# A decoder layer on eight cores: another issue order, a token-first layout of the queries, and the router's matmuls between those of the first two expert units

**Profiler page.** How to read it: one execution, slowest core, us unless ns; L and a number is a source line. 1 busy time by engine, 2 the same in 40 slices (tenths; PEclk the granted TensorE clock), 3 DMA queues, 4 the chain that set the end, 5 groups by cost and what they waited for, 6 DMA issues and landing times.

```text
span 128.5 us, 2758 instructions; the slowest of 8 cores (124.6 to 128.5 us)
## 1 busy us (share of the span) xinstructions
PE 113.0 (88%) x858; PEld 88.4 (69%) x858; DVE 87.9 (68%) x332; ACT 72.7 (57%) x314; POOL 42.2 (33%) x62
## 2 busy tenths in 40 slices
PE   5965995999399999997969987999799999999990
PEld 2325994998279975985736865678469788688870
DVE  5959885293342554579285899699896898828853
ACT  3043453097439459917649899499999450440520
POOL 7630800019459600008950023000200064440670
PEclk9999999757756855999996899999999999999999
DMA  3898232999940500000000000000000000011002
GB/s 102 166 314 235 64 102 60 224 185 126 258 182 8 156 0 0 5 0 0 3 0 5 0 3 0 0 5 0 0 5 5 0 0 3 1 40 46 0 0 82
DMA packets 6574, 7.66 MB, mean 60 GB/s; under 512 B 928, under 2 KB 4512, under 8 KB 6560
## 3 DMA queue, kind: packets, MB, share of 16 engines
q1 hardware_dynamic: 6560, 7.49, 23.9%
HBM read 5.91 MB, written 0.52 MB: 50 GB/s over the span
## 4 chain that ended last, share of the span: by engine, by line
PE 64%; DVE 11%; issue 8%; ACT 7%; DMA 6%; SPq 2%; DVEq 0%
PE bank L1397 14%; PE bank L1314 12%; PE bank L1219 10%; ACT e L609 6%; DMA c_in<-ctx 6%; PE bank L1326 4%; PE bank L1171 3%; PE bank L1203 3%; PE bank L1343 3%; PE bank L1352 3%; DVE bank L926 3%; PE bank L1367 2%; PE bank L1287 2%; PE bank L1383 2%; DVE stats L751 2%
## 5 line engine op out<-in xcount | busy, mean ns | idle before, releaser
L593 ACT ACTIVATE e<-bank,nmax 128x128 f32<-128x128 f32 x64 | 22.5, 391 | 15.6 <-PE bank L1326 10.6
L609 ACT ACTIVATE e<-bank,nmax 128x128 f32<-128x128 f32 x64 | 22.6, 387 | 4.2 <-DVE nmax L926 4.0
L1397 PE MATMUL bank<-w_experts,turned_h 128*128 128x512 f32 x96 | 23.5, 397 | 0.3 <-issue 0.3
L1397 PEld LDWEIGHTS bank<-w_experts,turned_h 128*128 128x128 f32 x96 | 17.6, 188 | 4.2 <-issue 0.7
L1314 PE MATMUL bank<-laid_queries,laid_keys 16*128 16x128 f32 x128 | 15.6, 437 | 3.7 <-issue 3.7
L926 DVE CUSTOM_DVE_ANT_0 bank<-bank,mask 128x128 f32<-128x128 f32 x64 | 16.5, 324 | 1.7 <-PE bank L1343 1.7
L1314 PEld LDWEIGHTS bank<-laid_queries,laid_keys 16*128 16x128 f32 x128 | 14.2, 328 | 4.9 <-issue 4.9
L855 DVE TENSOR_REDUCE nmax<-bank 128x4 f32<-128x512 f32 x16 | 10.1, 685 | 10.7 <-PE bank L1314 10.7
L463 POOL TENSOR_TENSOR y<-y,scaled 128x256 f32<-128x256 f32 x14 | 10.3, 736 | 21.6 <-DVE y L1014 17.5
L478 POOL TENSOR_TENSOR rstd<-rstd,minus_half 128x2 f32<-128x2 f32 x6 | 4.2, 700 | 39.6 <-DVE rstd L758 39.6
L593 ACT ACTIVATION_READ_ACCUMULATOR e<-bank,nmax 128x1 f32 x64 | 14.7, 230 | 0.0
(11 more groups left out here) (123 smaller groups left out, 191.0 us busy)
## 6 DMA issues: line engine op xcount, KB each, us to landing
expert_raw<-experts SPq DMA_DIRECT2D x8, 256.0 KB, 6.4
e<-w_split SPq DMA_DIRECT2D x3, 256.0 KB, 6.1
x_in<-x SPq DMA_DIRECT2D x2, 256.0 KB, 2.9
c_in<-ctx SPq DMA_DIRECT2D x2, 256.0 KB, 7.3
e_t<-w_split SPq DMA_DIRECT2D x1, 512.0 KB, 8.0
laid_keys<-keys SPq DMA_DIRECT2D x8, 64.0 KB, 4.0
laid_queries<-queries SPq DMA_DIRECT2D x8, 64.0 KB, 4.1
w_o<-w_out SPq DMA_DIRECT2D x1, 512.0 KB, 7.4
```

The lines of the kernel that those rows point to most:

```text
L593: last = nc.scalar.activation(e1[:, n % SLOTS, k, :], held(f"s{u}", g)[:, k * P:(k + 1) * P], ACT.Exp, bias=nmax1[g][:, u, k:k + 1], scale ...
L609: last = nc.scalar.activation(e2[:, n % SLOTS, k, :], held(f"c{u}", g)[:, k * P:(k + 1) * P], ACT.Exp, bias=nmax2[g][:, u, k:k + 1], scale ...
L1397: last = nc.tensor.matmul(held(f"f{f}", g), turned_h3[g][:, xp, c, b * TOK:(b + 1) * TOK], WE[:, wp, c * EX // 2 + f // PAIR, :], start=(k ...
```

**Old kernel.**

| what | value |
|---|---|
| time before, median of 3 runs | 130.49 us (129.99 to 138.87) |
| the profiled execution: its own time | 130.32 us |
| its span on the slowest core (8 cores: 124.6 to 128.5 us) | 128.5 us |
| PE (TensorE matmul) busy | 113.0 us, 88% |
| PEld (TensorE weight load) busy | 88.4 us, 69% |
| DVE (VectorE) busy | 87.9 us, 68% |
| ACT (ScalarE) busy | 72.7 us, 57% |
| POOL (GpSimd) busy | 42.2 us, 33% |
| granted TensorE clock, mean of the eight cores' 0.892 to 0.932 | in 40 slices of the span: 9999999757756855999996899999999999999999 |

**Computes.**

```python
x = x + self_attn(layernorm(x))          # 16 heads; Q, K, V are (X @ W + b).reshape(N, heads, L, dh); softmax over axis 2 (the query axis)
x = x + cross_attn(layernorm(x), ctx)    # 16 heads; scores only where |i - j| <= 64; softmax over the keys
h = layernorm(x).reshape(-1, 256)
probs = softmax(h @ router_w.T)          # 8 experts
topk_vals, topk_idx = top_k(probs, 2)
topk_w = topk_vals / (topk_vals.sum(-1) + 1e-6)
expert_out = einsum('nh,eho->eno', h, expert_weights)
out = x + sum over the two of (expert_out[topk_idx] + topk_vals) * topk_w
```

**Modification.** Four things are changed together. (1) The router's matmuls of a pair, which were a call of their own (`route`), are issued inside `run_experts` of units 0 and 1, each directly ahead of the expert matmul that has the same stationary operand; the logits are ready after unit 1. (2) The queries are stored in the same token-first order as the keys, so TensorE reads both with a step of 8 elements. (3) Keys and queries are laid half by half, and each half has its own semaphore, so the first self scores wait for the first halves alone. (4) The order of the calls is another on all engines, and so is the order of the loads and the assignment of PSUM banks: the second pair's x is loaded behind the first weights, TensorE projects k1 of the first pair ahead of the first turn of the context, VectorE splits k1's weights ahead of the second pair's layer norm, and v2 and v1 are projected later. Every computation is still done.

The diff, cut to its core (the list of banks, and the orders of GpSimd, ScalarE and much of VectorE and TensorE are left out):

```diff
--- before.py
+++ after.py
...
@@ -294,15 +294,9 @@
 
             return held(name, g)[:, c * TOK2:(c + 1) * TOK2].rearrange("p (b t) -> p b t", b=PAIR)
 
-        def halves_of(target, g, c):
-            return target[g][:].rearrange("p b h c t -> p (b h) c t")[:, :, c, :]
-
-        def by_half(name, g):
-            return held(name, g)[:, 0:TOK2].rearrange("p (q t) -> p q t", t=HALF)
-
-        def keys_by_token(g, c):
-
-            return halves_of(keys1, g, c).rearrange("p q (t e) -> p q t e", e=8)
+        def laid_order(target, g, c):
+
+            return target[g][:].rearrange("p b h c t -> p (b h) c t")[:, :, c, :].rearrange("p q (t e) -> p q t e", e=8)
 
         def by_token(name, g):
             return held(name, g)[:, 0:TOK2].rearrange("p (q e t) -> p q t e", e=8, t=8)
@@ -358,10 +352,10 @@
             def lay(name, g, natural, to):
                 wait_alone(sp, emptied[f"{name}a"], g + 1)
                 wait_alone(sp, emptied[f"{name}b"], g + 1)
-                for b in range(PAIR):
-                    for half in range(2):
+                for half in range(2):
+                    for b in range(PAIR):
                         row = (2 * b + half) * QUADRANT
-                        sp.dma_start(to[g][row:row + HD], natural[g][:, b, half]).then_inc(laid[name][g], 16)
+                        sp.dma_start(to[g][row:row + HD], natural[g][:, b, half]).then_inc(laid[name][g][half], 16)
 
             def lay_k1(g):
                 lay("k1", g, keys1, laid_keys)
@@ -375,23 +369,23 @@
                 sp.dma_start(out_g[g][:, b], y[g][:, b]).then_inc(stored, 16)
 
             load_x(0)
-            load_x(1)
             load_first(0)
             load_column_biases()
+            load_x(1)
             load_first(1)
-            load_first(2)
             load_context(0)
             load_later()
-            load_row_biases()
-            load_router()
-            load_context(1)
+            load_first(2)
             lay_k1(0)
             lay_q1(0)
+            load_row_biases()
             load_plain()
+            lay_k1(1)
+            lay_q1(1)
+            load_context(1)
             load_experts(0)
             load_experts(1)
-            lay_k1(1)
-            lay_q1(1)
+            load_router()
             load_experts(2)
             load_experts(3)
             load_out2()
...
@@ -549,10 +543,10 @@
                 nc.scalar.activation(to, source, ACT.Identity, bias=column_bias(name, 0)).then_inc(emptied[f"{name}a"], 1)
 
             def copy_k1_first(g):
-                copy_first("k1", g, keys_by_token(g, 0), by_token("k1a", g))
+                copy_first("k1", g, laid_order(keys1, g, 0), by_token("k1a", g))
 
             def copy_q1_first(g):
-                copy_first("q1", g, halves_of(queries1, g, 0), by_half("q1a", g))
+                copy_first("q1", g, laid_order(queries1, g, 0), by_token("q1a", g))
 
             def copy_q2_first(g):
                 copy_first("q2", g, queries2[g][:, :, 0, :], channels("q2a", g))
...
@@ -947,7 +941,7 @@
                 nc.vector.tensor_tensor(o2_flat, held("attended", g), o2_flat, ALU.mult).then_inc(o2_divided, 1)
 
             def router_max(g):
-                dve.wait_ge(logits_ready, g + 1)
+                dve.wait_ge(logits_ready, PAIR * (g + 1))
                 nc.vector.tensor_reduce(r_nmax[:], logits(g), AX.X, ALU.max, negate=True).then_inc(r_maxed, 1)
 
             def wide(a, n):
@@ -1026,127 +1020,127 @@
                         in1=y[g][:, b, :], op0=ALU.mult, op1=ALU.add).then_inc(added[b], 1)
 
             make_warm()
+            make_halves()
             make_spreads()
-            make_halves()
             statistics1(0)
             normalize1(0)
+            split_low("k1")
+            scale_biases()
+            make_even_bias()
+            low_h1(0)
             statistics1(1)
+            split_low("q1")
+            copy_k1_second(0)
             normalize1(1)
-            split_low("k1")
-            low_h1(0)
-            scale_biases()
-            split_low("q1")
             low_c(0)
-            make_even_bias()
-            copy_k1_second(0)
+            split_low("k2")
+            copy_q1_second(0)
             low_h1(1)
-            copy_q1_second(0)
-            split_low("k2")
-            copy_q1_second(1)
             split_low("v1")
             split_low("v2")
+            copy_k2_odd(0)
+            copy_q1_second(1)
+            self_max(0, 0)
             copy_k1_second(1)
-            copy_k2_odd(0)
-            add_v2(0)
-            self_max(0, 0)
             self_max(0, 1)
             self_max(0, 2)
+            self_invert(0, 0)
             self_max(0, 3)
             self_max(0, 4)
             self_max(0, 5)
-            self_invert(0, 0)
             self_invert(0, 1)
-            add_v1(0)
             self_invert(0, 2)
+            add_v2(0)
+            self_invert(0, 3)
             self_max(0, 6)
             self_max(0, 7)
-            self_invert(0, 3)
+            self_invert(0, 4)
+            add_v1(0)
             self_max(1, 0)
             self_max(1, 1)
-            self_invert(0, 4)
-            self_invert(0, 5)
-            add_v1(1)
             self_max(1, 2)
...
@@ -1301,18 +1295,19 @@
 
             def self_scores(g, j):
 
-                if j == 0:
-                    pe.wait_ge(laid["k1"][g], 32 * PAIR)
-                    pe.wait_ge(laid["q1"][g], 32 * PAIR)
+                if j < 2:
+                    pe.wait_ge(laid["k1"][g][j], 16 * PAIR)
+                    pe.wait_ge(laid["q1"][g][j], 16 * PAIR)
                 for b in range(PAIR):
                     wait(pe, *freed_before(f"s{2 * j + b}", g))
                 for k in range(4):
                     for b in range(PAIR):
                         e = self_heads(j) + k
                         row = (2 * b + e // 8) * QUADRANT
-                        keys = laid_keys[g][row:row + HD].rearrange("r c (t e) -> r (c t) e", e=8)[:, :, e % 8]
-                        last = nc.tensor.matmul(held(f"s{2 * j + b}", g)[:, k * P:(k + 1) * P], keys,
-                                                laid_queries[g][row:row + HD, :, e % 8 * 8:e % 8 * 8 + 8], start=True, stop=True)
+                        keys, queries = (a[g][row:row + HD].rearrange("r c (t e) -> r (c t) e", e=8)[:, :, e % 8]
+                                         for a in (laid_keys, laid_queries))
+                        last = nc.tensor.matmul(held(f"s{2 * j + b}", g)[:, k * P:(k + 1) * P], keys, queries,
+                                                start=True, stop=True)
                 last.then_inc(self_scored, 1)
 
             def self_weights(g, u):
@@ -1372,31 +1367,26 @@
                 pe.wait_ge(r_spread, g + 1)
                 turn("turn_r", g, r_wide)
 
-            def route(g):
-                if g == 0:
+            def run_experts(g, f):
+
+                if g == 0 and f == 0:
                     pe.wait_ge(router_ready, 2)
-                pe.wait_ge(emptied["turn_h3"], g + 1)
-                wait(pe, *freed_before("logits", g))
-                for b in range(PAIR):
-                    for k, (wp, xp) in enumerate(PRODUCTS):
-                        for c in range(C):
-                            last = nc.tensor.matmul(logits(g)[:, b, :], turned_h3[g][:, xp, c, b * TOK:(b + 1) * TOK],
-                                                    router_t[:, wp, c, :], start=(k == 0 and c == 0),
-                                                    stop=(k == 2 and c == C - 1))
-                last.then_inc(logits_ready, 1)
-
-            def run_experts(g, f):
-
-                if g == 0 and f == 0:
                     pe.wait_ge(experts_low, CHUNKS)
                 pe.wait_ge(emptied["turn_h3"], g + 1)
+                if f == 0:
+                    wait(pe, *freed_before("logits", g))
                 wait(pe, *freed_before(f"f{f}", g))
                 b = f % PAIR
                 for k, (wp, xp) in enumerate(PRODUCTS):
                     for c in range(C):
-                        last = nc.tensor.matmul(held(f"f{f}", g), turned_h3[g][:, xp, c, b * TOK:(b + 1) * TOK],
-                                                WE[:, wp, c * EX // 2 + f // PAIR, :],
-                                                start=(k == 0 and c == 0), stop=(k == 2 and c == C - 1))
+                        tokens = turned_h3[g][:, xp, c, b * TOK:(b + 1) * TOK]
+                        first, final = k == 0 and c == 0, k == 2 and c == C - 1
+                        if f < PAIR:
+                            routed = nc.tensor.matmul(logits(g)[:, b, :], tokens, router_t[:, wp, c, :], start=first, stop=final)
+                        last = nc.tensor.matmul(held(f"f{f}", g), tokens, WE[:, wp, c * EX // 2 + f // PAIR, :],
+                                                start=first, stop=final)
+                if f < PAIR:
+                    routed.then_inc(logits_ready, 1)
```

(216 more changed lines are left out.)

2 lines of the change are left out of this document (1 added, 1 removed), and 42 rows, old and new, of the table BANK_USERS.

**Estimate beforehand.** TensorE was taken to bound the kernel, busy 113.0 of 128.5 us. The sum was 130.5 - 3.1 (start) - 1.2 (router) + 0.3 (end) = 126.5 us, stated as 127.0 for possible losses in the middle, range 124.0 to 131.0.

**Outcome.** Slower: a run takes 1.7% more time than it did.

| what | before | after |
|---|---|---|
| time, median | 130.49 us (first three executions) | 132.34 us (132.16 to 132.74) |
| ratio of the times | 1 | 1.017, 95% interval 1.011 to 1.022 |
| span of the slowest core in the profiled execution | 128.5 us | 130.3 us (8 cores: 126.8 to 130.3) |
| PE busy on it | 113.0 us | 116.7 us |

The account below looks back on a forecast made before the run.

Parts of the forecast that it names:

- The start: Up to the first self scores: k1 starts about 1.8 us earlier, 1.3 us of a later wait returns, together 3.1 us.
- The router between the experts' matmuls: In the expert units: a pair's router matmuls cost 0.3 us instead of 1.50, gaining 1.2 us, counted once.
- The delay of the logits: At the second pair's end: logits come 1.5 us later, so its router gain is worth nothing; 0.3 us taken off.
- The way to a slower kernel that the forecast named: Self scores stream step-8 queries at half rate, or the clock stays low longer: 134 us; slower by over 2%: 0.12.
- new stops in the middle: In the reordered middle: new stops before a bank or softmax may lose some, so 127.0 us instead of 126.5.

**Why the prediction was wrong.**

Forecast were 127.0 us, 124 to 131; measured 132.34, slower by 1.7% where faster by 2.7% was forecast. The main cause: the second pair's end, from the turn of its last layer norm to the last sum, grew from 15.6 us to 18.2 us on cores that kept TensorE's clock and to 21 us on five of eight cores, on which the clock fell to half. Up to that turn the kernel was 1.8 us ahead (median of the cores). The first growth comes with the router's matmuls between the experts' (2.3 us when put alone into the kernel before), the second with the idle stretch of 1.7 us that the moved expert unit left.

- **The start: right in kind, and more than forecast.** The forecast said that the first projection would start 1.8 us earlier and the first self scores 3.1 us, by taking the context's load and the second pair's layer norm from in front of the first projection. Medians of the cores: 12.03 to 10.13 us and 23.03 to 18.64 us. Of these 4.4 us, 3.1 were still there at the first expert matmul (92.30 to 89.22), though one turn of the cross attention now stands behind that matmul and no longer ahead of it, and 1.8 us at the turn of h3 of the second pair. From that first expert matmul to the turn it took 17.6 us and no longer 16.3, with the first pair's last expert unit now ahead of the turn. Without the two harmful parts below, with all the rest of the change, the kernel took 128.4 us, against 129.9 to 130.5 us of the kernel before on other chips.

- **The router between the experts' matmuls: wrong in size, and the step that failed first.** The forecast was 0.3 us in place of 1.50 us for a pair, a gain of 1.2 us. That number needs loads of the stationary operand that are shared or hidden. The trace shows a load for each matmul (24 for the router's and 96 for the experts', as before), and from one expert matmul to the next 0.34 us, against 0.23 us without a router matmul ahead. That is 12 x 0.11 = 1.3 us for a pair, and the router's matmuls alone also start 0.11 us apart, so nothing was saved (the 1.50 us run to the end of the last of them). With the second pair's router put between in the kernel before, and nothing else, TensorE's last matmul ended 14.6 us behind the turn, as without it. The Trainium skill, "TensorE: Matmul & The Clock Gate", section "LDWEIGHTS (loading the stationary operand)", has a load's time in ns as its columns divided by 1.2, from which 107 ns for 128 columns is an estimate. The trace is near it at full clock, where the loads of the router alone start 0.11 us apart; at half clock they start 0.21 us apart, and the measurement decides.

- **The delay of the logits: right in kind, too small.** The forecast said that the second pair's router gives nothing, as its logits come 1.5 us later, and took 0.3 us off for it. The logits of a pair come when both units are done, after twelve pairs of matmuls that take 4.1 us where the router alone took 1.50. The exp behind them started 2.8 us later (3.8 us behind the turn before, 6.6 us after, full clock), and the last sum ended 2.5 us later. Almost no slack took it up. Behind that exp stand 4.5 us of small operations, most on VectorE, then the sums (114.50 to 119.04 us before). Before, the last sum ended 1.0 us behind the last matmul. The changed kernel ends on a queue of scaled copies and sums: on core 5, which keeps its clock, the last matmul ends at 121.13 us and the last sum at 124.42, and the chain of waits there goes through ScalarE, GpSimd and VectorE (start us, us, what):

```profile
117.78 1.21 ACT scaled L640 x3
119.01 0.75 POOL y L457
...
120.80 0.74 POOL y L457
...
121.69 0.73 POOL y L457
...
123.42 0.49 DVE y L1018
123.94 0.48 DVE y L1018
```

  Putting this part alone into the kernel before lengthened the stretch from 15.6 to 17.9 us, and taking it out of the changed kernel brought the time from 130.1 to 128.4 us (with the gap below filled in both).

- **The gap ahead of the second pair's experts: not seen at all.** In the kernel before, the first pair's last expert unit (1.4 us of matmuls) stood behind the turn and filled TensorE's wait while ScalarE and VectorE wrote the high and low parts (timeline of the kernel before, core 7):

```profile
110.69 0.66 PE L1171 MATMUL bank<-ident,h 128*128 128x128 f32 x4 [0.23 <-DVE h L764]
...
111.10 1.63 PE L1397 MATMUL bank<-w_experts,turned_h 128*128 128x512 f32 x6
...
112.01 0.69 DVE L788 TENSOR_TENSOR turned_h<-bank,turned_h 128x512 fp32r<-128x512 f32 x1 [0.46 <-ACT turned_h L532]
...
112.75 1.50 PE L1383 MATMUL bank<-router_t,turned_h 128*128 128x8 f32 x12
```

  The change put the unit ahead of the turn. TensorE stood still for 1.7 us, and on five of eight cores the granted clock then went to half (1.2 GHz) for about 10 us of the experts' matmuls. The other three cores had the same wait, 1.72 to 1.76 us, and kept their clock; why they did stays open. This swap stood in the diff. The same window of the changed kernel on core 6 (clock fell) and then on core 5 (kept): stretch, length, busy us and instructions of PE, PEld, DVE, ACT, POOL, then the clock, DMA share, GB/s:

```profile
110.00:114.00 4.00, 4.00 (x15) 3.42 (x14) 1.29 (x3) 0.57 (x2) 2.70 (x4) 0.52 0.10 33
```

```profile
110.00:114.00 4.00, 4.00 (x23) 3.41 (x23) 1.16 (x6) 0.61 (x4) 1.99 (x3) 1.00 0.20 68
```

  TensorE is busy for all 4 us in both, with 15 matmuls at a clock of 0.52 and 23 at 1.00. With the unit put back behind the turn the clock stayed full on all eight cores and the time was 130.1 us, on another chip. With the unit moved ahead in the kernel before, and nothing else, the clock fell on seven of eight cores and the time went from 129.9 to 132.6 us, on one chip. From the first expert matmul of the first pair to the last sum, that swap cost 1.0 us on the one core that kept its clock and 2.5 us on the others (31.9 us before, 32.9 and 34.4 to 34.5 us with it).

- **The way to a slower kernel that the forecast named: half of it.** The forecast gave 134 us if the queries, read with a step of 8 elements, streamed at half the rate, or if the clock stayed low for longer. The step cost next to nothing: the self scores' 128 matmuls had a mean of 438 ns and 16.0 us busy, against 437 ns and 15.6 us before. A clock that stays low for longer did come, but at the end, where the row of the clock had shown full speed before.

The changed kernel's slowest core ended 5.3 us later behind the turn than that of the kernel before. With both parts undone it was still 1.0 us later on four cores with full clock, and 1.6 us on the four others, whose granted clock was 0.81 near the end. Of the 1.0 us, 0.6 us is the low part of the turned h and 0.4 us the maximum of the logits, both of which VectorE now does behind 2.1 us of the first pair's sums; this is read from the trace, and no run took these sums away. The forecast allowed something for new stops in the middle (127.0 in place of 126.5 us), and for none at the end.

**What to carry to other kernels.**

Two matmuls with the same stationary operand, issued one behind the other, cost two weight loads here; look in the trace whether a load is shared before counting on it. A matmul of 8 columns cost 0.11 us between wide ones, as much as alone. What stands at the end of a long chain of small operations (logits here) should be issued early and not spread among other work, as delaying it delays the end. Work that fills TensorE's wait for a turned operand is worth more than its own time: an idle stretch of 1.4 to 1.7 us could here cost half the clock in the dense stretch behind it.

**What the runs showed of the hardware that was not expected.**

- A gap of 1.4 to 1.7 us ahead of a dense stretch of matmuls was enough for the granted clock to fall from its full level (2.4 GHz) to half (1.2 GHz) for 3.4 to 10.2 us, in the stretch behind it. With the unit in its place behind the turn, and so waits of under 1 us, it fell to half on none of the eight cores, in the kernel before and in two forms of the changed one. The Trainium skill, "TensorE: Matmul & The Clock Gate", Part 1, says that the gate's default state is the throttled one and that recent activity releases it. These runs agree, and also show that the same program does and does not fall on neighbouring cores.
- What stood right behind the gap may matter too. Where it was the router's twelve matmuls of 8 columns alone, the clock fell on 8 of 8 cores (changed kernel with its router apart) and on 7 of 8 (kernel before with the gap). Where it was these matmuls between wide ones, it fell on 5 of 8 (changed kernel) and on 2 of 8 (kernel before with the gap and the router between). Without this gap it fell to half on none, with the router alone as with it between. This is one profiled execution of each kernel, so it is a hint and not shown.
- A matmul pair of 8 and 512 columns with the same stationary operand takes 0.34 us at full clock and 0.64 us at half clock, each with its two loads. At half clock matmuls of 512 columns alone start 0.43 us apart and those of 8 columns alone 0.21 us, so there too the pair costs the sum of the two.
